# A quarter of its own for each load, store and wback fetch, with SyncE waiting for TensorE's strips

### Which function is being tuned?

```
x = x + 0.5 * ffn(layernorm(x))     # 8 experts, top 2; an expert counts only if it got <= cap tokens
x = x + attn(layernorm(x))
x = x + 0.5 * ffn(layernorm(x))

attn: q = x @ Wq.T; k = x @ Wk.T; v = x @ Wv.T      (split into 16 heads)
      logits = q k^T / sqrt(16), where |i - j| <= 128 or i == 0 or j == 0, else -inf
      out = softmax(logits) v;  return out @ Wo.T
ffn:  probs = softmax(x @ gate.T); top2
      counts = tokens of each expert; keep = counts <= cap (1.25 * N / 8)
      kept experts: silu(x w1 + b1) w2 + b2, times the probability; others give 0
```

### What does the change do?

Every load into the ring, every store but those of the last batch, and each later fetch of wback of the first pass gets a quarter from a table, in place of one worked out from its chunk's. Before each of them SyncE also waits until TensorE has done the strips up to and including that quarter. The quarter 1100 of the last load, past the 1024 strips, has no such wait.

```diff
-        LOADS_AT_END = (-22, -14, -6, 80)
+        LOAD_AT = (157, 172, 194, 203, 355, 355, 371, 388, 419, 434, 447, 466, 589, 623, 624, 651, 663, 675, 689, 722, 848, 880, 896, 913, 1010, 1016, 1018, 1100)
+        STORE_AT = (381, 397, 405, 420, 625, 637, 667, 679, 886, 910, 918, 933)
+        WBACK_AT = (218, 468, 740)
...
+            ringed = [i for i, (phase, b, _, _) in enumerate(order) if phase == "LATE" or b]
+
+            def strips_by(quarter):
+
+                return quarter + 1 if 0 <= quarter < BATCH * nb else 0
...
-                if phase == "LATE" and b == nb - 1:
-                    end(BATCH * nb + LOADS_AT_END[c], "LOAD", i)
+                if first and i in ringed:
+                    begun = LOAD_AT[ringed.index(i)]
+                    end(begun, "LOAD", i, strips_by(begun))
                 else:
-                    end(at + plan["LOAD"] if b or phase == "LATE" else -96, "LOAD", i)
+                    end(at + LATE["LOAD"] if phase == "LATE" else at + EARLY["LOAD"] if b else -96, "LOAD", i, 0)
...
-                    end(at + plan["STORE"], "STORE", i)
+                    stored = STORE_AT[4 * b + c] if first and b < nb - 1 else at + plan["STORE"]
+                    end(stored, "STORE", i, strips_by(stored) if first else 0)
...
-                end(BATCH * b - 40 if b else OPENING["WBACK"], "WBACK", b)
+                fetched = WBACK_AT[b - 1] if b else OPENING["WBACK"]
+                end(fetched, "WBACK", b, strips_by(fetched))
...
                         if kind == "LOAD":
-                            i, = n
+                            i, strips_before = n
+                            if strips_before:
+                                sp.wait_ge(S["a_full"], strips_before)
...
                         elif kind == "WBACK":
-                            b, = n
+                            b, strips_before = n
+                            if strips_before:
+                                sp.wait_ge(S["a_full"], strips_before)
...
                         elif kind == "STORE":
-                            i, = n
+                            i, strips_before = n
+                            if strips_before:
+                                sp.wait_ge(S["a_full"], strips_before)
```

### What does the profiler show before the change?

One profiled execution on the slowest core, in us unless ns is written; L12 is line 12 of the kernel. 1 busy time (PEld: TensorE's weight loads), 2 busy tenths in 40 slices (PEclk: granted clock), 3 DMA queues, 4 the chain that ended last, 5 costly groups with the idle time before them and its releaser, 6 DMA issues.

```text
span 851.6 us, 50575 instructions
## 1 busy us (share of the span) xinstructions
PE 812.9 (95%) x21504; PEld 619.7 (73%) x21505; DVE 736.3 (86%) x2788; ACT 625.4 (73%) x1394; POOL 509.4 (60%) x880
## 2 busy tenths in 40 slices
PE   9798999999999999999999999999999999999897
PEld 8555677767777777677778777776878777776675
DVE  7798799998987899999978788998997789999864
ACT  2258978888777666888787766789787766788971
POOL 3212556986554565887654555789655455665772
PEclk9999999999999999999999999999999999999999
DMA  7632223342214344442223235524222343323003
GB/s 230 108 91 63 72 74 118 110 128 68 85 55 121 100 104 145 115 125 81 80 78 85 85 92 143 166 65 125 79 80 63 113 110 102 118 78 127 7 28 106
DMA packets 93210, 83.55 MB, mean 98 GB/s; under 512 B 17584, under 2 KB 92208, under 8 KB 92976
## 3 DMA queue, kind: packets, MB, share of 16 engines
q1 hardware_dynamic: 91376, 78.91, 31.4%
q10 hardware_dynamic: 1600, 1.31, 1.0%
HBM read 20.66 MB, written 8.39 MB: 34 GB/s over the span
## 4 chain that ended last, share of the span: by engine, by line
PE 73%; DVE 9%; ACT 7%; POOL 5%; issue 4%; DMA 1%; SPq 0%; ACTq 0%; POOLq 0%; DVEq 0%
PE bank L1120 14%; PE bank L1068 12%; PE bank L1102 11%; PE bank L957 11%; PE bank L940 7%; PE bank L972 7%; DVE bank L1526 5%; PE bank L1142 3%; ACT probs L1246 3%; PE bank L926 2%; PE bank L878 2%; POOL xn L1273 1%; POOL probs L1330 1%; ACT k_stack L1250 1%; ACT pieces L1196 1%
## 5 line engine op out<-in xcount | busy, mean ns | idle before, releaser
L1246 ACT ACTIVATE probs<-bank 128x384 f32<-128x384 f32 (+1 forms) x1024 | 457.9, 479 | 148.3 <-PE bank L1102 131.5
L1526 DVE CUSTOM_DVE_ANT_0 bank<-bank,con 128x288 f32<-128x288 f32 x1024 | 496.3, 516 | 63.6 <-PE bank L1068 56.3
L1068 PE MATMUL bank<-k_stack,q_stack 96*32 96x288 bf16 x4096 | 333.6, 288 | 5.9 <-DVE row_max L1526 2.4
L1102 PE MATMUL bank<-q_stack,k_stack 99*32 99x288 bf16 (+3 forms) x4096 | 328.3, 284 | 8.7 <-ACT probs L1246 5.8
L1120 PE MATMUL bank<-probs,v_sb 128*32 128x128 f32 x5888 | 313.8, 272 | 7.3 <-POOL probs L1330 3.1
L1325 POOL TENSOR_SCALAR_AFFINE_SELECT probs<-probs 128x512 f32<-128x512 f32 x240 | 154.7, 645 | 166.8 <-ACT probs L1246 166.5
L1120 PEld LDWEIGHTS bank<-probs,v_sb 128*32 128x32 f32 x5888 | 199.8, 110 | 39.1 <-issue 7.4
L1068 PEld LDWEIGHTS bank<-k_stack,q_stack 96*32 96x32 bf16 x4096 | 135.1, 95 | 64.4 <-DVE row_max L1526 18.2
L1102 PEld LDWEIGHTS bank<-q_stack,k_stack 99*32 99x32 bf16 x4096 | 131.3, 94 | 61.2 <-ACT probs L1246 40.0
L1330 POOL TENSOR_SCALAR_AFFINE_SELECT probs<-probs 128x512 f32<-128x512 f32 x240 | 152.4, 635 | 21.5 <-ACT probs L1246 21.5
L957 PE MATMUL bank<-xnT,wqk_sb 128*32 128x256 f32 x2048 | 161.5, 381 | 0.6 <-DVE neg_max L1548 0.5
(11 more groups left out here) (124 smaller groups left out, 737.0 us busy)
## 6 DMA issues: line engine op xcount, KB each, us to landing
q_stack<-pieces SPq DMA_DIRECT2D x384, 64.0 KB, 2.7
k_stack<-pieces SPq DMA_DIRECT2D x364, 64.0 KB, 2.7
x_ring<-in_x SPq DMA_DIRECT2D x28, 512.0 KB, 5.3
out_x<-x_ring SPq DMA_DIRECT2D x15, 512.0 KB, 3.3
attn<-in_x SPq DMA_DIRECT2D x4, 512.0 KB, 6.3
wback_sb<-in_wback SPq DMA_DIRECT2D x8, 256.0 KB, 5.6
k_stack<-pieces ACTq DMA_DIRECT2D x20, 64.0 KB, 3.6
q_stack<-neg_max SPq DMA_DIRECT2D x48, 16.0 KB, 2.2
```

Of the source, the lines that this page charges most:

```text
L1068: last = pe.matmul(a_ring[i % len(a_ring)][SP * s:SP * (s + 1), 0:WIN], q_stack[g % 2][0:KROWS, h, q:q + SP], k_stack[g % 2][0:KROWS, h, q ...
L1102: last = pe.matmul(score_bank(i)[SP * s:SP * (s + 1), start:final], k_stack[g % 2][0:SROWS, h, WINDOW + P * j + SP * s:WINDOW + P * j + SP ...
L1246: act.activation(probs[:, j % 4, h, c0:c1], score_bank(i)[:, c0:c1], ACT.Exp, scale=LOGIT_SCALE).then_inc(S["exp_ready"], 1)
L1526: dve.tensor_tensor_reduce(out=a_ring[i % len(a_ring)][:, 0:WIN], in0=a_ring[i % len(a_ring)][:, 0:WIN], in1=mask, scale=1.0, scalar=con[: ...
```

### How fast was the old version?

| | |
|---|---|
| median of 3 runs | 853.99 us (851.49 to 855.13) |
| profiled execution, its time | 853.34 us |
| its span | 851.6 us |
| granted TensorE clock, mean | 0.997 |
| TensorE matmul busy | 812.9 us (95%) |
| VectorE busy | 736.3 us (86%) |
| ScalarE busy | 625.4 us (73%) |
| GpSimd busy | 509.4 us (60%) |
| DMA moved | 83.55 MB, mean 98 GB/s |

### Did it help?

About level: a run takes 0.36% less time than it did.

The changed kernel took 850.99 us, the median of 22 runs (847.45 to 854.01), beside 853.61 us for the kernel before in 22 runs (848.21 to 859.06). The ratio is 0.9964, 95% interval 0.995 to 0.9978: 0.36% faster. The profiled execution of the changed kernel took 851.08 us with a span of 849.3 us. Matmul busy time is the same, 812.9 us; what went is idle time.

A forecast was written before the change was run, and what follows sets the result against it. It took TensorE to bound the kernel (73% of the span), beside the engines that fill and empty its banks. 0 to 3 us lost and 0 to 3 us won back net about -0.5 us: 853.3 us, range 849 to 857.5.

The forecast's parts named there:

- The step that failed: All the kernel's waits: only two end on a DMA (2.2 and 1.5 us), so the change has next to nothing to remove.
- smoother transfers: DMA transfers over the whole kernel: 0 to 3 us won back, together with fewer waits labelled issue (4% of the chain).
- late ones: Transfers that arrive late in a few places: 0 to 3 us lost.
- the tightest loads: First late chunk's load starts after quarter 355, read at 364: 6.3 us against a 5.3 us median load; others 10 quarters or more.
- the stack copies that start at their own quarter: Stacks behind a held load or store (quarters 651, 667): 11.8 us needed, 16 quarters give 12.6 us; fits barely.
- The way to the other side: Stacks behind a waiting load land late two or three times a batch, each 1 to 2 us on TensorE: 860 us; slower 0.16.
- SyncE's 70.0 us of standing at stores: SyncE stood 70.0 us in 20 waits, stack copies behind it; TensorE never waited for those beyond 2.2 us.

### Why the prediction held, with one step wrong

The main cause of the measured 2.6 us (853.61 to 850.99 us): the kernel before issues six 512 KB stores each with a 512 KB load 0.5 to 0.6 us behind it, ahead of the stack copies, and in the crowd the 16 KB pages of TensorE's instructions can come late, so that TensorE halts with all its data ready. The change takes five of the six pairs apart. With only the six pairs put back into the changed kernel it took 856.01 us, 1.0018 of the kernel before (0.999 to 1.0045), where the change has 0.9964. What is shown is that the places of these 12 transfers carry the win, and that it goes with their bytes; that the distance within a pair does it, rather than the place of each, is the reading that fits the traces best.

- The forecast was 853.3 us, a range of 849 to 857.5 and most likely no difference above 0.5%. The time, 850.99 us, lies in the range and the gain is 0.36%. The forecast gain of about 0.5 us was a fifth of the real one. It was the difference of two terms that could each be 0 to 3 us, and the range spans 1% of the time, so that the time lies in it says little for the working.
- The step that failed: since only 2.2 and 1.5 us of waits were put down to a DMA, and none to a ring load, a store or wback, the change would have next to nothing to remove, and of the waits labelled issue little would be traced to DMA. The label issue stands for time in which an engine waits for nothing that the profile shows, and in ten traces each of the 77 such waits of 0.3 us and more before a matmul ended 1.2 to 1.9 us after a page of TensorE's instructions was in. The largest halt of the kernel before, 1.75 us at 518.28 us, is labelled issue. With the loads and stores cut from 512 KB to 4 KB, and SyncE's issues and waits kept, the kernel before took 848.45 us, ratio 0.994 (0.9915 to 0.9966). So some 5 us were lost to DMA that no wait in the profile names.
- The sum named 0 to 3 us to be won by smoother transfers and 0 to 3 us to be lost by late ones. The first term measured 2.6 us in the medians, and 2.6 us less idle time in the three stretches of late chunks in one trace of each; the second shows as one wait of 0.7 us for a stack copy.
- Right but for 0.7 us: the tightest loads and the stack copies that start at their own quarter would still arrive in time. After the change VectorE waits for no ring load, though one more load than the forecast named is tight, with 9 quarters to its use and not 10 (the one after quarter 913, read at 923). TensorE waits 2.0 us for a stack copy in the opening, beside 2.2 us before, and then 0.7 us once at 575.4 us, where the kernel before doesn't wait.
- The way to the other side, stack copies two or three times late in each batch and 860 us, did not come: there was that one late copy in four batches.
- Right: SyncE's 70.0 us of standing at stores made no engine wait for data, as far as the profile names waits. What they did do is put the next load right behind the store, which the forecast missed. Afterwards it waits 52.5 us there and 48.7 us more for strips ahead of loads and stores, and the kernel is faster.
- Not needed for the win: the waits until TensorE has done its strips (its blocks of scores). The new order of the list without them took 849.39 us, ratio 0.9966 (0.9945 to 0.9987). The waits with the old quarters had 0.9982 (0.9962 to 1.0002), which leaves open whether they bring anything alone.

The Trainium skill, page "DMA: Bandwidth & Descriptors", section on queues, rings and completion order, says that each DMA engine takes turns between its queues, a whole packet at a time. That fits a page that comes late behind crowded queues; the trace shows that it was late (no packet of TensorE's instruction queue in 7.3 us at 70% busy engines), but not whether it waited in the engine, in the memory or before its request. That stays open. So does how much of the win each pair is worth, and whether some part of it comes from the other moved transfers: taking the pairs apart in the kernel before gave 0.9975 (0.9947 to 1.0002), which allows all of the win or none. Crowding is also not the only way to such a halt: one of 0.99 us at 801 us of the kernel before came with the DMA engines 7% busy in the 5 us ahead of it.

### What carries over to other kernels?

In a kernel with a long unrolled instruction stream, TensorE's idle time labelled issue is to be read against the DMA queues of its neighbourhood: if the bulk queue is 70% busy, the instruction queue has no packet for some 7 us, and TensorE goes on 1.2 to 1.9 us after the next one is in, the bytes are on the critical path though no semaphore says so. The missing packets alone don't tell it: 7.4 us without one passed at another pair of the kernel before, with no halt. Place large loads and stores that nobody hurries for some microseconds apart; a place in the issue order can be enough. A quick test of it is to cut the transfers to a few KB with all issues and waits kept, which shows about what there is to win; its results are wrong, so it serves for timing alone.

### What did the runs show of the hardware?

- A copy of 512 KB from DRAM to DRAM, waited for by nobody before the end, issued beside each of 40 transfers, costs 16.9 us (853.61 to 870.53 us), 0.4 us each, with 11 us more of TensorE's waits labelled issue, in a kernel whose DMA engines move 98 GB/s on average.
- The bytes moved in a stretch don't tell whether TensorE halts there. In the stretch of 485 to 530 us the kernel moves 111 GB/s before and 117 GB/s after, and TensorE's idle time falls from 1.74 to 0.01 us.
- TensorE's waits labelled issue are waits for pages of instructions: 77 of 77 before matmuls in ten traces, of 0.3 us and more, ended 1.2 to 1.9 us after a 16 KB packet of queue q8 was in.
- A halt can cost more than its length. With the six pairs put back, the granted clock was 1.00 up to the end of a halt of 1.86 us and 0.57 in the 4 us from 523.5 us on; behind the halt of 1.75 us in the kernel before it stayed at 1.00.
- The changed kernel's stores took 4.7 us to land in the median and those of the kernel before 3.3 us, while loads took 5.1 and 5.3 us. No run shows why: with the new order alone it was 3.8 us. Only SyncE waited for a store, 4.7 and 3.9 us once for its buffer.
